# The last three stages of a two-layer block kernel, run as one program of ten slots

### What does this kernel compute?

```python
x = x + 0.5 * L0_ffn(layernorm(x))       # f0: mixture of experts
x = x + L0_attn(layernorm(x))            # at: attention
x = x + 0.5 * L0_ffn(layernorm(x))       # f1: mixture of experts
x = x + 0.5 * L1_ffn(layernorm(x))       # l0
x = x + L1_attn(layernorm(x))            # mx: the mixing stage
x = x + 0.5 * L1_ffn(layernorm(x))       # l1
...
def L1_ffn(x):                           # per token
    base = x @ W.T + b
    topk_logits, topk_idx = top_k(x @ gate_w.T + gate_b, 2)       # of 8
    gates = softmax(topk_logits)
    xA = einsum('nd,erd->ner', x, lora_A)                          # rank 16
    delta = einsum('ner,eor->neo', xA, lora_B)
    return base + sum(take(delta, topk_idx) * gates)
def L1_attn(X):                          # per batch
    H = tanh(relu(rope(X @ W_Q)) + hh_b)
    out = group_norm_rows(H)             # 32 groups of 8 features in each row
    return swapaxes(out, -2, -1).reshape(B, T, C)
```

### Which lines change?

The stages l0, mx and l1 (now called A, M and C) become one program without loops or hand-offs between the stages. In slot n the engines work on A of batch n, M of batch n-1 and C of batch n-2, each engine in a fixed order. The layer norm's scaling goes from VectorE to ScalarE, as do the squares of the mixing stage and its last weighing; the biases go from GpSimd to a small matmul (`b`) and to ScalarE; the gates are computed for four tiles at once; the base projection is split from that of the gates and the adapters, with the eight PSUM banks as one tensor so that instructions can span two; the group scaling on GpSimd is in four pieces; each batch is stored when its C is done.

```diff
-        bank = [ctx.enter_context(nc.psum_tensor(f"bank{i}", [P, 512], F32))[:, :] for i in range(8)]
+        banks = ctx.enter_context(nc.psum_tensor("bank", [P, 8 * 512], F32))[:, :]
+        bank = [banks[:, i * 512:(i + 1) * 512] for i in range(8)]
...
-            with each_batch(g) as b:
-                ln_gpsimd(g, s, b)
-                need(g, s["xn"], (b + 1) * TILES)
-                x = X[:, bass.ds(b * TILES, TILES), :]
-                g.tensor_tensor(x, x, blh[:, :].unsqueeze(1).to_broadcast([P, TILES, E]), ALU.add).then_inc(s["biased"], 1)
...
+        xa_ps = banks[:, 2 * 512:4 * 512].rearrange("p (h c) -> p h c", c=512)[:, :, 0:2 * AW].rearrange("p h (j c) -> p h j c", c=AW)
+        out_ps = banks[:, 4 * 512:6 * 512].rearrange("p (j e) -> p j e", e=E)
+        mix_ps = banks[:, 6 * 512:8 * 512].rearrange("p (j e) -> p j e", e=E)
+        SLOTS = B + 2
+        LN_AT, UNIT = {("A", 0): 0}, {}
+        for sl in range(SLOTS):
+            for kind, b in (("A", sl + 1), ("M", sl), ("C", sl - 1)):
+                if 0 <= b < B and (kind, b) not in LN_AT:
+                    LN_AT[kind, b] = len(LN_AT)
+            for kind, b in (("A", sl), ("C", sl - 2)):
+                if 0 <= b < B:
+                    UNIT[kind, b] = len(UNIT)
+        def stages(sl):
+            return [b if 0 <= b < B else None for b in (sl, sl - 1, sl - 2)]
...
+            def base(kind, b):
+                n, u = LN_AT[kind, b], UNIT[kind, b]
+                need(t, s["added"], u)
+                need(t, s["bias"], 1)
+                for j in range(TILES):
+                    for k in range(KT):
+                        t.matmul(out_ps[:, j, :], lxnT[n % 3][:, k, j * P:(j + 1) * P], wl[:, k, 0:E],
+                                 start=(k == 0 and j % 2 == 0), stop=False, skip_group_check=True)
...
+            turn_x("A", 0)
+            project_a("A", 0)
+            for sl in range(SLOTS):
+                a, mx, c = stages(sl)
+                if a is not None:
+                    base("A", a)
+                if c is not None:
+                    turn_x("C", c)
+                if a is not None:
+                    turn_gated("A", a)
+                if c is not None:
+                    project_a("C", c)
+                if a is not None:
+                    lora("A", a)
+                if sl + 1 < B:
+                    turn_x("A", sl + 1)
+                if c is not None:
+                    base("C", c)
+                if mx is not None:
+                    turn_mixed(mx)
+                if a is not None:
+                    turn_x("M", a)
+                if c is not None:
+                    turn_gated("C", c)
+                if sl + 1 < B:
+                    project_a("A", sl + 1)
+                if c is not None:
+                    lora("C", c)
+                if a is not None:
+                    project_mix(a)
...
+            def normal(kind, b):
+                n = LN_AT[kind, b]
+                need(a, s["rstd"], n + 1)
+                need(a, s["xt"], (n - 1) * KT)
+                for j in range(TILES):
+                    i = n % 3 * TILES + j
+                    ins = a.activation(lxn[n % 2][:, j, :], X[:, b * TILES + j, :], ACT.Identity,
+                                       bias=lnb[:, i:i + 1], scale=lrs[:, i:i + 1])
...
+            def squares(b):
+                need(a, s["cen"], b + 1)
+                a.activation(sq[:, :, :], hh[:, :, :], ACT.Square).then_inc(s["sq"], 1)
...
+            def weighed(b, c):
+                need(a, s["hT"], b * KT + c + 1)
+                need(a, s["mixed"], b)
+                src = bank[6 + c][:, :].rearrange("p (f o t) -> p f t o", f=2, o=2)
+                a.activation(mixed[:, c, :].rearrange("p (f t o) -> p f t o", f=2, o=2), src, ACT.Identity,
+                             bias=gnb[:, c:c + 1], scale=gnw[:, c:c + 1]).then_inc(s["ev"], 1)
...
+            normal("A", 0)
+            turned("A", 0)
+            for sl in range(SLOTS):
+                la, mx, lc = stages(sl)
+                if lc is not None:
+                    turned("C", lc)
+                if la is not None:
+                    gates("A", la)
+                if mx is not None:
+                    tanh(mx)
+                if la is not None:
+                    gated("A", la)
+                if mx is not None:
+                    squares(mx)
+                if sl + 1 < B:
+                    normal("A", sl + 1)
+                    turned("A", sl + 1)
+                if la is not None:
+                    normal("M", la)
+                if mx is not None:
+                    root(mx)
+                if lc is not None:
+                    gates("C", lc)
+                if mx is not None:
+                    for k in range(KT):
+                        weighed(mx, k)
+                if la is not None:
+                    turned("M", la)
+                if lc is not None:
+                    gated("C", lc)
+                if mx is not None:
+                    normal("C", mx)
...
+        def el_gpsimd(g):
+            s = el
+            def spread(kind, b):
+                n = LN_AT[kind, b]
+                w = slice(n % 3 * TILES, (n % 3 + 1) * TILES)
+                need(g, s["aggr"], (n + 1) * TILES)
+                need(g, s["xn"], n - 2)
+                g.tensor_tensor(veps[:, :], lmv[:, w, 1], epsc[:, 0:TILES], ALU.add).then_inc(s["veps"], 1)
+                g.tensor_tensor(lnm[:, :], lmv[:, w, 0], mone[:, 0:TILES], ALU.mult).then_inc(s["veps"], 1)
+                need(g, s["veps"], 3 * n + 2)
+                g.tensor_tensor(lrs[:, w], veps[:, :], mhalf[:, 0:TILES], ALU.pow).then_inc(s["veps"], 1)
+                need(g, s["veps"], 3 * n + 3)
+                g.tensor_tensor(lnb[:, w], lnm[:, :], lrs[:, w], ALU.mult).then_inc(s["rstd"], 1)
+                need(g, s["rstd"], n + 1)
+            def scale(b):
                 need(g, s["rs8"], b + 1)
-                groups = hh[:, :, :].rearrange("p j (g c) -> p (j g) c", c=GC)
-                g.tensor_tensor(groups, groups, rs8[:, :].unsqueeze(2).to_broadcast([P, TILES * G, GC]),
-                                ALU.mult).then_inc(s["gn"], 1)
-            each_batch_ahead(g, lambda: normal(0), step)
-        def mix_vector(v):
-            s = mi
-            ch = Chain(v, s["chain"], 11, need)
-            def add(b):
-                need(v, s["tr"], b + 1)
-                need(v, s["biased"], b + 1)
-                for c in range(KT):
-                    for hf in range(2):
-                        x = X[:, b * TILES + 2 * c + hf, :]
-                        src = bank[6 + c][:, hf * E:(hf + 1) * E].rearrange("p (o t) -> p t o", o=2)
-                        ins = v.scalar_tensor_tensor(out=x.rearrange("p (t o) -> p t o", o=2), in0=src, scalar=gnw[:, c:c + 1],
-                                                     in1=x.rearrange("p (t o) -> p t o", o=2), op0=ALU.mult, op1=ALU.add)
-                ins.then_inc(s["x"], 1)
-            def step(b, has):
-                ch.start(b)
-                if has(1):
-                    ln_stats(v, s, b + 1)
-                need(v, s["prev"], b + 1)
                 for j in range(TILES):
-                    ps = bank[2 + j][:, 0:RD]
-                    v.tensor_tensor(mr[:, j, :], ps, rope_m[:, j, 0, :], ALU.mult)
-                    for o in range(2):
-                        ins = v.tensor_tensor(ms[:, j, :].rearrange("p (i o) -> p i o", o=2)[:, :, o],
-                                              ps.rearrange("p (i o) -> p i o", o=2)[:, :, 1 - o],
-                                              rope_m[:, j, 1, :].rearrange("p (i o) -> p i o", o=2)[:, :, o], ALU.mult)
-                ch.step(ins)
-                ins = v.tensor_tensor(mr[:, :, :], mr[:, :, :], ms[:, :, :], ALU.add)
+                    groups = hh[:, j, :].rearrange("p (g c) -> p g c", c=GC)
+                    g.tensor_tensor(groups, groups, rs8[:, j * G:(j + 1) * G].unsqueeze(2).to_broadcast([P, G, GC]), ALU.mult)\
+                     .then_inc(s["gn"], 1)
+            spread("A", 0)
+            for sl in range(SLOTS):
+                la, mx, lc = stages(sl)
+                if sl + 1 < B:
+                    spread("A", sl + 1)
+                if la is not None:
+                    spread("M", la)
+                if mx is not None:
+                    scale(mx)
+                    spread("C", mx)
...
+            def spread(kind, b):
+                n = LN_AT[kind, b]
+                if kind == "M":
+                    need(v, s["added"], UNIT["A", b] + 1)
+                if kind == "C":
+                    need(v, s["mixed"], b + 1)
+                need(v, s["aggr"], n * TILES)
+                need(v, s["rstd"], n - 2)
                 for j in range(TILES):
-                    v.scalar_tensor_tensor(out=pre[:, j, RD:E], in0=bank[2 + j][:, RD:E], scalar=0.0,
```

(211 more changed lines are left out.)

265 lines of the change are left out of this document (74 added, 191 removed).

### What does the profiler show before the change?

The page is one execution under the profiler, slowest core; times in us unless marked ns, Lnnn a source line. Parts: engine busy times, 40 slices in busy tenths (PEclk is TensorE's granted clock), DMA queues, the critical chain, the costliest instruction groups (busy, mean ns, idle before and its releaser), DMA issues.

```text
span 2360.1 us, 40496 instructions
## 1 busy us (share of the span) xinstructions
PE 2037.2 (86%) x9852; PEld 1282.3 (54%) x9853; DVE 1295.8 (55%) x3937; ACT 858.7 (36%) x2010; POOL 770.8 (33%) x811
## 2 busy tenths in 40 slices
PE   7999999999884899999998999999999986654464
PEld 4556777777442455555545556777777553343342
DVE  5542333333673777777745542333333667679775
ACT  1112333333552466666651112333333641122211
POOL 4776333334202111111104776333333012123221
PEclk9999999999997899999997999999999989967688
DMA  9523333332443333333306223333333530000001
GB/s 311 180 107 124 105 105 103 103 105 96 145 152 107 108 109 109 109 109 109 109 2 227 106 107 123 104 105 102 105 105 97 176 116 0 0 0 0 0 0 72
DMA packets 122849, 239.18 MB, mean 101 GB/s; under 512 B 21526, under 2 KB 88470, under 8 KB 120342
## 3 DMA queue, kind: packets, MB, share of 16 engines
q1 hardware_dynamic: 94102, 159.70, 22.4%
q0 software_dynamic: 27648, 77.89, 8.9%
q10 hardware_dynamic: 992, 0.27, 0.1%
HBM read 127.95 MB, written 109.45 MB: 101 GB/s over the span
## 4 chain that ended last, share of the span: by engine, by line
PE 68%; DVE 14%; issue 7%; POOL 5%; ACT 3%; DMA 2%; DVEq 1%; SPq 0%; ACTq 0%; POOLq 0%
PE bank L721 15%; PE bank L738 11%; PE bank L405 9%; PE bank L420 5%; POOL slots_in L986 4%; PE bank L1154 3%; PE bank L704 3%; PE bank L1553 3%; PE bank L731 3%; PE bank L1107 3%; PE bank L1075 2%; PE bank L1139 2%; PE bank L1184 1%; DVE work L1368 1%; PE bank L1085 1%
## 5 line engine op out<-in xcount | busy, mean ns | idle before, releaser
L836 POOL DMA_INDIRECT choices_out<-work x288 | 275.7, 957 | 464.7 <-DVE work L791 455.2
L721 PE MATMUL bank<-w,work 128*128 x1152 | 391.6, 462 | 0.0
L738 PE MATMUL bank<-w,work 88*128 x1152 | 296.0, 379 | 0.0
L1368 DVE TENSOR_REDUCE work<-bank 128x1 f32<-128x384 f32 (+3 forms) x352 | 221.3, 639 | 111.1 <-PE bank L1110 110.5
L1281 ACT ACTIVATE work<-bank 128x512 f32<-128x512 f32 (+1 forms) x352 | 192.9, 555 | 160.6 <-PE bank L1142 157.3
L721 PEld LDWEIGHTS bank<-w,work 128*128 128x128 f32 x1152 | 195.8, 190 | 65.4 <-issue 0.2
L405 PE MATMUL bank<-work,w 128*128 128x512 f32 x440 | 207.3, 623 | 1.5 <-ACT work L470 0.8
L738 PEld LDWEIGHTS bank<-w,work 88*128 88x128 f32 x1152 | 195.6, 190 | 15.8
L420 PE MATMUL bank<-ws,work 128*128 128x256 f32 (+1 forms) x768 | 195.4, 400 | 6.0 <-DVE work L668 6.0
L787 DVE TENSOR_TENSOR work<-work,bank 128x176 f32<-128x176 f32 x288 | 97.3, 338 | 187.1 <-ACT work L764 186.2
L755 ACT ACTIVATE work<-bank 128x256 f32<-128x256 f32 x288 | 110.6, 384 | 240.5 <-PE bank L704 221.7
(11 more groups left out here) (219 smaller groups left out, 3299.1 us busy)
## 6 DMA issues: line engine op xcount, KB each, us to landing
work<-slots_in SPq DMA_DIRECT2D x288, 136.0 KB, 2.1
work<-choices_out SPq DMA_DIRECT2D x64, 512.0 KB, 4.2
pieces<-work SPq DMA_DIRECT2D x96, 256.0 KB, 3.8
w<-pieces SPq DMA_DIRECT2D x64, 384.0 KB
w<-in_w SPq DMA_DIRECT2D x2, 5632.0 KB
w<-in_w SPq DMA_DIRECT2D x2, 2816.0 KB
choices_out<-work POOLq DMA_INDIRECT x288
X<-in_L_attn_x SPq DMA_DIRECT2D x8, 512.0 KB, 9.5
```

The costliest lines, as they stand in the source:

```text
L721: m = t.matmul(bank[2 + r % 2][:, 0:2 * I], xT[:, r % 2, k * P:(k + 1) * P], w13[:, k, bass.ds(expert[r] * (2 * I), 2 * I)], start=(k == 0 ...
L738: m = t.matmul(bank[6 + h][:, 0:E], hT[:, h, c * P:(c + 1) * P], w2[0:HK, c, bass.ds(expert[r - 2] * E, E)], start=(c == 0), stop=(c == 1))
L836: g.indirect_dma_start(YT[:, :], bass.IndirectOffsetOnAxis(yidx[:, (r - 2) % UNROLL:(r - 2) % UNROLL + 1], 0), ys[:, q, :], None).then_inc ...
L1368: v.tensor_reduce(nmx[:, n, hs[0]:hs[0] + len(hs)], max_bank(m, r)[:, 0:len(hs) * w].rearrange("p (h k) -> p h k", k=w), AX_X, ALU.max, ne ...
```

### How fast was the old version?

| | |
|---|---|
| median of 3 | 2360.24 us (2359.19 to 2364.02) |
| profiled execution | 2361.93 us, span 2360.1 us |
| busy in the span | PE 2037.2, PE weight load 1282.3, DVE 1295.8, ACT 858.7, POOL 770.8 us |
| chain that ended last | PE 68%, DVE 14%, issue 7%, POOL 5%, ACT 3%, DMA 2% |
| stores of the result | 8 issued from 2347.15 us on, after l1 |

### What was predicted before the run?

Hand-offs between engines bound l0 and l1, VectorE nearly the mixing stage. Six slots of 36 us (216), filling 60, draining 40 and store 5 make a tail of 321 us against 428: 2253 us, range 2218 to 2290.

### What happened to the run time?

Change in run time: -2.6%.

The kernel with the change takes 2299.9 us (2298.2 to 2302.7) against 2362.1 us for the kernel before on the same chip; the ratio is 0.9738, with a 95% interval of 0.9721 to 0.9755. It is 62 us faster; 2253 us were forecast, in a range of 2218 to 2290.

The account below looks back on a forecast made before the run.

Parts of the forecast that it names:

- the last part only: Tail of the kernel (l0, mixing stage, l1, stores): only this part changes, from 428 us of 2360 to 321.
- VectorE's own work: Tail: about 39 us a batch before; 4.9 us of norm scaling and some 7 us more leave 27 to 28 a slot.
- VectorE was to wait 8 us a slot: Full slots of the tail: hand-offs that stay under fixed engine orders cost 8 us, making a slot 36 us.
- filling: Start of the tail: the two slots that fill take about 60 us.
- draining with the store: End of the tail: the two slots that drain take 40 us, the last batch's store 5 us.
- the cause of the wait: ScalarE in a slot: Exp of the gates sits behind C's turned batch, part of the 8 us of waits.
- its clock to stay near 0.90: TensorE in the slots: busier than in l0, so its clock stays near 0.90, not the mixing stage's 0.70.
- The splitting of the group scaling in four pieces: Group scaling in each slot: the splitting itself is worth about a microsecond a slot at most.
- The way to the other side: Tail: in-order streams tie the batches, ten slots of 45 us, tail 450 us, kernel 2382 us; chance of slower 0.03.

### Why was the prediction wrong?

The kernel was forecast at 2253 us, between 2218 and 2290, and took 2299.9; the kernel before took 2362.1. The direction was right, and of the 107 us forecast 62 came.

The main cause of the gain is the overlap of the three stages: with the same program run one stage after the other the kernel took 2389.3 us, 89 us more than with three batches at once and 30 us more than the kernel before. Three batches, one each of A, M and C, took 13.5 + 26.4 + 13.5 us apart and 41.8 us in one slot. About 10 of the 62 us are the stores, which no longer wait for the end. How much the leaner instructions would gain without the overlap is not shown: one after the other, A and C were 16 and 15 us shorter than l0 and l1 had been, and M 70 us longer than the mixing stage, where the kernel before has work on the next batch beside each batch and this run had not. The new A and C around the old mixing stage were not run; they would have saved some 41 us, the 10 of the stores among them (an estimate, added up from the lengths of the stages).

The gain is 45 us short of the forecast mainly because a full slot took 41.8 us in place of 36. The main cause of that is one position in ScalarE's fixed order, Exp (and Tanh with it) behind a copy that waits for TensorE, together with the lower clock that TensorE has after such a wait: 5.0 us a slot.

Point by point:

- That the change acts on the last part only: right. It started at 1930 us, where it had started at 1931.5, and took 367.3 us in place of 428.6, 61 of the 62 us.
- VectorE's own work was to fall to 27 or 28 us a slot: it fell further, to 24.0 us in the mean of the six full slots.
- VectorE was to wait 8 us a slot, and a slot to take 36: this term failed, and the miss is mostly here. VectorE waited 17.7 us in a mean slot of 41.8, and the six full slots took 250.5 us in place of 216. With filling (63 against 60) and draining with the store (54 against 45) the tail comes to 367 against 321.
- The forecast had named the cause of the wait, Exp of A's gates behind the copy of C's transposed batch on ScalarE, and priced it too low. In one slot it cost VectorE 4.2 us and TensorE 2.8. With Exp and Tanh moved ahead of that copy and nothing else changed, the kernel took 2271.1 us and a slot 36.8 us: this one position in one engine's order cost 5.0 of the 5.8 us by which a slot overran. That the rest is so small is partly luck: VectorE then still waited 12.9 us a slot, 4.9 more than forecast, and its own work was some 4 us less than forecast.
- TensorE was to be busier than in l0, and so its clock to stay near 0.90: this step failed too, and more than half of what Exp's position cost came by it. In 40 us windows of the full slots TensorE was busy 69 to 76% of the time, against 65% over l0, and still the granted clock was 0.79 to 0.88, as its work came in bursts between waits. In one slot the clock was 0.58 behind a wait of 2.8 us and 0.50 behind one of 6.4 us, and a projection that takes 2.02 us at the full clock took 3.83. When Exp came early, the clock over the six full slots rose from 0.82 to 0.89, and of the 29.7 us by which these slots got shorter 13.2 were the waits and 16.5 the slower matmuls behind waits. When the waits were filled with unused matmuls, both projections took 2.02 us, though the kernel, with Exp still late, only fell to 2286.8 us. The Trainium skill, "TensorE: Matmul & The Clock Gate", section "HAM oscillation — how this bites in real kernels", tells of a kernel whose TensorE waits for data between short bursts and begins each burst at half rate. The trace agrees: 0.50 over the 9 us behind the longest wait of the slot.
- The splitting of the group scaling in four pieces was to be worth about a microsecond a slot at most: no gain of it was found. In one piece the scaling took 1.96 us, in four 2.39, and the kernel took 2294.5 us, not told apart from 2299.9.
- The way to the other side, ten slots of 45 us by fixed orders that tie the batches together, was no far-off case: the full slots came to 41.8 us.

### What carries over to other kernels?

When several chains share engines with fixed orders, walk one full round for each small instruction that another engine waits for, and place it behind nothing that waits longer than it does; here moving 0.2 us of Exp and a Tanh gave 29 us. Price a wait of TensorE with the slower work behind it: here that move took 13.2 us of waits out of six slots, and 16.5 us of slower matmuls and transposes went with them. To learn what an overlap is worth, run the same program with the overlap off, since leaner instructions and overlap come in one edit, and read the result stage by stage: here the mixing stage lost 70 us where it gave up an overlap between batches that the kernel before had.

### What did the runs show of the hardware?

- A mean busy share says little of the granted clock. At 72% busy in bursts the clock was 0.80 in one window of 40 us and 0.88 in another, while l0 of the kernel before had 0.90 at 66%.
- Loading the weights follows the clock. Sixteen loads and matmuls of 136 columns took 2.02 us at the full clock and 3.83 at the low one, and a load by itself 0.19 and 0.34 us.
- A `tensor_tensor` of VectorE on four columns with both inputs in SBUF, 0.17 us in the median and 0.47 beside the four scaling pieces of GpSimd, took 1.82 us beside one scaling instruction of 1.96 us and ended with it. The Trainium skill, "SBUF — State Buffer", section "Who interferes with whom", says that a VectorE instruction with two SBUF inputs contends with a GpSimd instruction that reads SBUF, and that the port pair the two share is an exclusive lock. The run agrees, with these 1.82 us.
- The norm of 128 x 256 values took 0.59 us an instruction on ScalarE, with scale and bias from SBUF, where VectorE had needed 0.41: moving work off a busy engine made it 2.1 us per batch in place of 1.4, on the path of the norm.
